# Another order of the groups in the node passes of a graph transformer kernel

## The diff under test

Every engine except PE and SP gets another order in its list. POOL in the first node pass still gathers one group ahead and takes its sum (`gain`) one step later; in the last pass it sums first and gathers two groups ahead. On DVE `residual1`, which makes y, moves from offset -1 to 0. ACT in the last pass stores one step later, ahead of everything else. LAG, the number of extra steps at the end, goes from 7 to 8.

```diff
--- before.py
+++ after.py
@@ -1524,7 +1524,7 @@
 
 
 
-                LAG = 7
+                LAG = 8
 
                 @block.sync
                 def _(sp):
@@ -1577,13 +1577,17 @@
                                 pool.wait_ge(s_st[g.u], g.h * 16)
                         pool.tensor_tensor(to[0:P, :, :], sg[0:P, :, :], add, ALU.add).then_inc(s_o, 1)
 
-                    gather(group(0, 2))
+                    if last_layer:
+                        order = [(-4, gain), (2, gather)]
+                    else:
+                        order = [(1, gather), (-5, gain)]
+                    for n in range(2 if last_layer else 1):
+                        gather(group(n, 2))
 
                     def step(g):
-                        if near(g, 1):
-                            gather(near(g, 1))
-                        if near(g, -4):
-                            gain(near(g, -4))
+                        for d, part in order:
+                            if near(g, d):
+                                part(near(g, d))
                     over_groups(pool, step, LAG)
 
                 @block.tensor
@@ -1681,10 +1685,10 @@
                         norm_apply(act, N3, g, res[g.u][0:g.P, :, :], o[g.u][0:g.P, :, :])
 
                     if last_layer:
-                        order = [(-2, norm1), (-6, norm3), (-2, scale), (-4, norm2), (-7, store), (-2, relu),
-                                 (-5, root3), (-1, root1), (-3, root2)]
+                        order = [(-8, store), (-2, norm1), (-4, norm2), (-2, scale), (-6, norm3), (-1, root1),
+                                 (-2, relu), (-5, root3), (-3, root2)]
                     else:
-                        order = [(-6, store), (-2, norm1), (-4, norm2), (-2, scale), (-1, root1), (-2, relu),
+                        order = [(-2, norm1), (-6, store), (-1, root1), (-2, scale), (-4, norm2), (-2, relu),
                                  (-3, root2)]
 
                     def step(g):
@@ -1760,12 +1764,13 @@
                         norm_recip(dve, N3, g)
                         norm_bias(dve, N3, g)
 
-                    order = [(-2, rstd1), (-4, rstd2), (-3, residual), (-1, residual1),
-                             (-1, stats1), (-1, meanvar1), (-4, gain), (-3, stats2), (-3, meanvar2), (2, places)]
                     if last_layer:
-                        order = [(-2, rstd1), (-6, rstd3), (-4, rstd2), (-3, residual), (-5, stats3),
-                                 (-1, residual1), (-4, gain), (-3, stats2), (-1, stats1), (-5, meanvar3), (-1, meanvar1),
-                                 (-3, meanvar2), (2, places)]
+                        order = [(-2, rstd1), (-6, rstd3), (-4, rstd2), (-1, stats1), (2, places), (-1, meanvar1),
+                                 (-3, residual), (0, residual1), (-5, stats3), (-3, stats2), (-5, meanvar3),
+                                 (-3, meanvar2), (-4, gain)]
+                    else:
+                        order = [(-2, rstd1), (-1, meanvar1), (-4, rstd2), (2, places), (-3, residual),
+                                 (0, residual1), (0, stats1), (-3, stats2), (-3, meanvar2), (-4, gain)]
 
                     places(group(0, 2))
                     places(group(1, 2))
```

## The program it belongs to

```python
h_att = attn.reshape(n, D) @ Wo + bo
h = _layer_norm(h + h_att, g1, be1)
ffn = jax.nn.relu(h @ W1 + b1) @ W2 + b2
h = _layer_norm(h + ffn, g2, be2)
...
x = _layernorm(x + _L1_gnn_ref(x, src, dst, ...), axis=-1)
```

## The kernel as it stood

| what | value |
|---|---|
| time, median of 3 runs | 5764.07 us (5736.95 to 6424.91) |
| profiled execution, its own time | 5761.8 us |
| its span in the profile | 5760.1 us |
| PE busy, share of the span | 4063.1 us, 71% |
| DVE busy | 3650.7 us, 63% |
| ACT busy | 2576.4 us, 45% |
| POOL busy | 3477.1 us, 60% |
| DMA, mean | 109 GB/s |

### Its profile

How to read it: one execution, slowest core, us unless ns; L and a number is a source line. 1 busy time by engine, 2 the same in 40 slices (tenths; PEclk the granted TensorE clock), 3 DMA queues, 4 the chain that set the end, 5 groups by cost and what they waited for, 6 DMA issues and landing times. The chain is left out here.

```text
span 5760.1 us, 86696 instructions
## 1 busy us (share of the span) xinstructions
PE 4063.1 (71%) x18851; PEld 2698.4 (47%) x18851; DVE 3650.7 (63%) x12419; ACT 2576.4 (45%) x6179; POOL 3477.1 (60%) x3574
## 2 busy tenths in 40 slices
PE   5668886666775778777757777677787765666665
PEld 2356664553443656665623333356666652222222
DVE  6768873336887555555558888555555546766666
ACT  1235543335887222222247777412222215677777
POOL 0047770006776777777756666677777755666665
PEclk9999995558998898999989999889888887888887
DMA  3244444555665333333333333233333333333333
GB/s 86 95 119 149 153 136 112 125 122 122 151 149 125 99 103 102 104 103 103 100 84 104 104 103 104 82 101 103 102 101 101 103 85 95 96 109 104 109 107 94
DMA packets 635824, 626.52 MB, mean 109 GB/s; under 512 B 116723, under 2 KB 472540, under 8 KB 635744
## 3 DMA queue, kind: packets, MB, share of 16 engines
q1 hardware_dynamic: 492426, 341.32, 20.8%
q0 software_dynamic: 101120, 207.49, 15.1%
q10 hardware_dynamic: 42198, 76.82, 3.5%
HBM read 363.35 MB, written 261.97 MB: 109 GB/s over the span
## 5 line engine op out<-in xcount | busy, mean ns | idle before, releaser
L1553 POOL DMA_INDIRECT n_ag<-proj_rows,n_node_at x784 | 750.5, 957 | 575.0 <-issue 287.3
L624 POOL DMA_INDIRECT edge_rows<-s_rows,s_place x392 | 381.6, 973 | 476.2 <-issue 468.6
L1606 PE MATMUL banks<-n_h1T,w 128*128 128x512 f32 (+1 forms) x784 | 523.6, 804 | 165.7 <-ACT n_h1T L1647 165.7
L1295 POOL DMA_INDIRECT a_hd<-h,a_ix x392 | 395.2, 1008 | 129.8 <-issue 124.3
L1078 POOL DMA_INDIRECT z_mg<-mean_rows,z_node_at x392 | 385.6, 984 | 132.6 <-issue 124.0
L1295 POOL DMA_INDIRECT a_hd<-x,a_ix x392 | 387.0, 987 | 130.0 <-issue 124.8
L1295 POOL DMA_INDIRECT a_hs<-x,a_ix x392 | 375.6, 958 | 141.0 <-issue 107.3
L635 DVE TENSOR_TENSOR same<-slant,ages 128x512 f32<-128x512 f32 x294 | 203.6, 692 | 398.4 <-ACT ages L806 258.7
L1295 POOL DMA_INDIRECT a_hs<-h,a_ix x392 | 376.3, 960 | 125.7 <-issue 107.0
L1432 PE MATMUL banks<-ident,a_hs 128*128 128x128 f32 x784 | 153.6, 328 | 407.3 <-DMA a_hd<-h,a_ix 203.2
L1597 PE MATMUL banks<-ident,n_xh 128*128 128x128 f32 (+1 forms) x784 | 139.5, 305 | 423.6 <-ACT n_xh L1023 423.6
(11 more groups left out here) (212 smaller groups left out, 10885.7 us busy)
## 6 DMA issues: line engine op xcount, KB each, us to landing
attn_rows<-a_ar SPq DMA_DIRECT2D x196, 272.0 KB
proj_rows<-a_po SPq DMA_DIRECT2D x196, 256.0 KB
m_rows<-edge_rows SPq DMA_DIRECT2D x98, 262.0 KB
snap<-snapb SPq DMA_DIRECT2D x99, 256.0 KB
mean_rows<-m_mo SPq DMA_DIRECT2D x98, 258.0 KB, 3.4
s_past<-snap SPq DMA_DIRECT2D x98, 256.0 KB
s_rows<-in_edge_attr SPq DMA_DIRECT2D x97, 256.0 KB
z_xr<-in_x SPq DMA_DIRECT2D x97, 256.0 KB, 3.2
```

Source lines behind the costliest of these rows:

```text
L624: pool.indirect_dma_start(edge_rows, bass.IndirectOffsetOnAxis(place[g.u][:, c:c + 1], 0), rows[g.u][:, c, :], None).then_inc(s_scat[g.u], 16)
L1295: pool.indirect_dma_start(to[g.u][:, c, :], None, table, bass.IndirectOffsetOnAxis(ix[g.u][:, c, k:k + 1], 0))\
L1553: pool.indirect_dma_start(ag[g.u][0:g.P, c, :], None, proj_rows, bass.IndirectOffsetOnAxis(at[g.u][0:g.P, c:c + 1], 0))\
L1606: pe.matmul(banks[:, bank, 0:W], w1[:, l, 128 * k:128 * (k + 1)], h1T[g.u][:, 0:W], start=True, stop=True).then_inc(s_w1, 1)
```

## A guess before measuring

With a POOL-DVE loop of the last pass cut, the fullest engine's work was to bound each group. Savings of 131 us (last pass) and 40 (first), less 16 for lag, made 155: 5764 - 155 = 5609 us, range 5530 to 5720.

## Timing with the edit

New time over old: 0.9671, so faster.

The changed kernel takes 5563.03 us (median of 4 runs, 5555.55 to 5564.91) against 5757.67 us before (median of 4 runs, one more than the 3 above), 195 us less. The ratio is 0.9671, 95% interval 0.9641 to 0.9701. The profiled execution of the changed kernel has a span of 5563.2 us, 196.9 us under the span of before. (One of the 4 runs of before, 6424.91 us, was a slow one: it counts in the median and in no ratio, and without it the median of before is 5751.28 us.)

A forecast was written before the change was run, and what follows sets the result against it.

The forecast's parts named there:

- 131 us saved in the last pass: Last node pass: 98 groups each 1.34 us shorter, from 9.89 us to 8.55 us, saving 131 us.
- 40 in the first: First node pass: 98 groups each 0.41 us shorter, from 7.46 us to 7.05 us, saving 40 us.
- 16 lost to the extra lag step: Both passes: one more step of lag in each costs some 16 us.
- In the last pass a loop between POOL and DVE sets this.: Last pass, 9.89 us a group: DVE waits 3.08 us for POOL's sum, POOL 2.29 us for n_y before gathering.
- n_y comes a step earlier and ahead of those statistics.: Last pass, DVE: making n_y earlier cuts the loop, leaving the fullest engine's work as limit; 8.55 us a group taken.
- asks for an n_y long made: Last pass, POOL: the gather no longer sits 2.29 us waiting for n_y.
- The new pace: Last pass, us a group: POOL 7.5 to 8.0, ACT about 8.0, DVE 6.1 to 8.6; 8.55 taken.
- the forecast's rival: Both passes: POOL's sums hold DVE fully; last gains 0.2 us a group, first loses it; about 5780 us; within 2%: 0.27.
- the sum still collide with DVE: First pass: POOL's sum still meets DVE's work though n_y moves a step ahead; 7.05 us a group, POOL needing 6.8.

## Looking back

### Why the prediction was right, and which step of it failed

The forecast was 5609 us with 0.70 for faster by over 2%; the measured time is 5563 us, 3.3% less than before and inside the range of 5530 to 5720. The direction held. Of the three terms, 131 us saved in the last pass, 40 in the first and 16 lost to the extra lag step, the runs show 147, 51 and hardly anything. The account of how the gain is made was incomplete, and that its new pace of the last pass (8.55 us a group for 8.37) came so near is in part luck. Times a group are taken from the starts of POOL's sums.

**The main cause.** The last pass gave 146.8 of the 197 us, and it gave them through three edits of one list, DVE's: n_y (the residual sum of residual1, which POOL's next gathers wait for) is made ahead of the third norm's statistics, and a whole step earlier, and the product n_sg (gain), which POOL's sum waits for, stands at the end of the list. The kernel before with these three edits alone ran the last pass at 8.38 us a group, the changed kernel at 8.37, the kernel before at 9.89.

**"In the last pass a loop between POOL and DVE sets this."** The forecast had one loop: POOL gathers and sums, DVE waits for the sum, takes its statistics, makes n_y, and POOL gathers on; cut it, and the fullest engine is the limit. The loop was there, but it was one of two of nearly equal length. The other runs from the start of ACT's first norm to the end of its second (5.2 us, read with n_y ahead of the statistics and nothing else changed), to DVE's n_sg, and through what stands behind n_sg in the list back to ACT's first norm. With n_y ahead and a step earlier but n_sg left in the middle, a group took 9.77 us and DVE waited 83.2 us of 400 for ACT's n_xo. With n_sg last and n_y left, it took 9.65, and POOL waited 92.0 us of 400 for n_y. Each loop hid the gain of cutting the other. This is the step that failed: the forecast cut one loop and didn't ask what would end the group next, and it gave n_sg's new place no term at all.

**"n_y comes a step earlier and ahead of those statistics."** Right as a pair, and the step earlier is the larger part of it: with n_sg last, a group took 9.65 us with n_y behind the statistics, 9.29 with it ahead, and 8.38 with it ahead and a step earlier. (A step earlier but behind them was not run.) With n_y ahead of the statistics and nothing else changed the kernel was 0.4% slower, and 10.08 us a group in the last pass. DVE's wait for the sum ahead of n_y was gone, but a bias instruction of 0.16 us ahead of n_y in the list lasted 1.25 us, to the end of POOL's sum, so n_y followed that sum as before.

**POOL's part.** The forecast leaned on a gather that "asks for an n_y long made", which is so, but by DVE's doing. POOL's new order of the last pass (sum first, gathers two groups ahead) put into the kernel before alone gave a ratio of 0.9999, and taken out of the changed kernel it left the last pass at 8.36 us. ACT's list of the last pass put back left it at 8.36 too. With DVE's list of that pass put back it was 9.64 us.

**The new pace.** POOL was put at 7.5 to 8.0 us and DVE at 6.1 to 8.6, with 8.55 chosen, so the number came from the top of DVE's range. 8.37 was measured, and POOL's round accounts for it: 5.2 us of gathers with gaps (5.0 forecast; a gather took 1.035 us on average for 0.95), 2.5 us of sums, 0.67 us waiting for n_sg (up to 0.5 forecast). DVE is busy 377 of 400 us, but its work is less than that: with the three edits alone it was busy 317 of 400 at the same pace. Part of its busy time is being held: n_sg took 1.85 us on average for 0.69. So the forecast's rival, that POOL's sums would now hold DVE by their length, did come about in part in the last pass, but the pace stayed that of the kernel with the three edits alone, where DVE was busy 60 us less. Which of the two engines one would have to relieve next, no run tests.

**The first pass.** 0.41 us a group were forecast, 50.7 us or 0.52 a group came. In 400 us of it (3100 to 3500) POOL's waits for n_y fell from 42.9 to 4.3 us and n_y from 1697 to 773 ns on average, while the kernel did 58 groups for 53; the rows of the two kernels are below. A group of the first pass now has 0.19 us of POOL waiting for DVE (n_y and n_node_at) for 0.81, and all else in POOL's round is as it was: a gather with its gap of issue takes (259.3 + 56.8) / 231 = 1.37 us, before (203.3 + 86.5) / 212 = 1.37. The forecast had the sum still collide with DVE there; it mostly does not any more. That n_y now lies clear of POOL's sum fits the gain but was not isolated: putting DVE's old list back there, with POOL's sum left a step later, closed another loop (n_sg waits for POOL's sum, the sum for four gathers, the gathers for an n_y behind n_sg) and the pass took 10.85 us a group. Which of the new orders of POOL, ACT and DVE make the 51 us of this pass stays open.

Before, first pass, lines of 400 us:

```profile
L1553 POOL DMA_INDIRECT n_ag<-proj_rows,n_node_at x212 | 203.3, 959 | 129.4 <-issue 86.5 <-DVE n_y L1719 42.9
...
L1719 DVE TENSOR_TENSOR n_y<-n_ag,n_hr 128x512 f32<-128x512 f32 x53 | 90.0, 1697 | 0.0
```

After, the same stretch:

```profile
L1553 POOL DMA_INDIRECT n_ag<-proj_rows,n_node_at x231 | 259.3, 1122 | 68.1 <-issue 56.8 <-DVE n_node_at L1707 7.0 <-DVE n_y L1723 4.3
...
L1723 DVE TENSOR_TENSOR n_y<-n_ag,n_hr 128x512 f32<-128x512 f32 x58 | 44.8, 773 | 10.0 <-ACT n_xh L1023 7.5
```

**The lag.** 16 us were put down for one more step at the end of each pass, a full group's pace each. It hardly shows: at the end of the last pass the last sum is followed by 9.8 us for 8.6, and at the end of the first it is 6.8 us in both kernels from the last sum to the first instruction of the next part of the program.

### What to carry to other kernels

In a pipeline of in-order queues, list every closed round that crosses the engines, with its length, before cutting one: two rounds of nearly equal length (9.65 and 9.77 us a group here, each with the other cut) made each edit by itself look nearly worthless (ratios 1.004 with n_y ahead, 0.998 with n_y ahead and a step earlier, 0.997 with n_sg last), while the same edits together gained 2.5%. Give a result that another engine waits for a whole step of lead, and put instructions that wait for a late engine at the end of the list. Count a long sum on POOL as a dependency of every DVE instruction with two inputs in SBUF that can meet it, though no semaphore says so.

### What the runs showed of the hardware

DVE instructions with two inputs in SBUF were held while POOL summed: in the last pass of the changed kernel n_sg took 1.87 us for 0.68; with n_y ahead of the statistics and nothing else changed, a bias instruction (n_norm1nm) took 1.25 us for 0.16. n_y2T, with one of its inputs in PSUM, was not: in the changed kernel with DVE's list of the last pass put back it ran from 5202.06 beside a sum from 5201.68 to 5202.95, and took its usual 0.75 us. The Trainium skill, SBUF — State Buffer, section Who interferes with whom, states that a DVE instruction with two SBUF inputs contends with a GpSimd instruction that reads SBUF; the traces agree.

Starting first did not help DVE's long instructions. In the first pass before, n_y started at 3308.12 and POOL's sum at 3308.55, yet n_y ended at 3310.39, 0.56 us after the sum. The changed kernel's n_sg started at 5212.50, 0.04 us ahead of the sum, and ended 0.56 us after it. A short one was not held: n_norm1nm at 5214.49 in the changed kernel, again 0.04 us ahead of a sum, took its 0.16 us, while the one at 5205.96, 0.04 us behind a sum's start, took 1.24. The Trainium skill, SBUF — State Buffer, section Who interferes with whom, has it that issue order and not the shape of the operation decides who blocks. The short instructions agree with that; by the starts in these traces the long ones do not, as POOL's sum won although it came second. Why, stays open.

A gather's issue on POOL is held by DVE as well. It takes 0.95 us, but the one that started at 5209.84, 0.07 us after n_y, took 1.43 us, until 0.82 us after n_y's end; one that started at 5200.35, with n_y from 5201.23, took its 0.95 us. One at 5201.60, 0.37 us after the start of that n_y, took 1.13 us, again until 0.82 us after its end. In the first pass the mean gather rose from 959 to 1122 ns. That cost POOL's round nothing, as the gaps of issue fell by as much, from 0.41 to 0.25 us a gather: before, POOL's sum ended at 3309.83, and the gather behind it started only at 3311.19, 0.80 us after the held n_y's end. The Trainium skill, in the same section of SBUF — State Buffer, infers that a tensor_tensor on DVE leaves descriptor generation on GpSimd alone; the lengthened gathers speak against that.
